# Top-16 attention: the mask moved from VectorE's weights to GpSimd and TensorE, in two phases

**Profile.** How to read it: one execution, slowest core, us unless ns; L and a number is a source line. 1 busy time by engine, 2 the same in 40 slices (tenths; PEclk the granted TensorE clock), 3 DMA queues, 4 the chain that set the end, 5 groups by cost and what they waited for, 6 DMA issues and landing times. The chain is left out here.

```text
span 2978.5 us, 41792 instructions
## 1 busy us (share of the span) xinstructions
PE 2174.8 (73%) x15446; PEld 1311.1 (44%) x15446; DVE 1827.2 (61%) x4730; ACT 1447.9 (49%) x2508; POOL 445.3 (15%) x140
## 2 busy tenths in 40 slices
PE   7755994769936688888376659938699357888883
PEld 5422442424323466766243324424244235667671
DVE  4335862577423899999123467536684229999981
ACT  1332772427624576776123327714376236767661
POOL 1000000000000354444000000000000004444430
PEclk9866997779955799999678769968698558999996
DMA  3024202142022201000001142021320221010000
GB/s 125 6 28 66 39 14 29 30 63 51 2 32 24 44 13 26 14 1 1 5 31 12 21 66 47 6 32 36 64 41 1 33 36 31 14 26 13 1 1 8
DMA packets 31466, 84.47 MB, mean 28 GB/s; under 512 B 6336, under 2 KB 22592, under 8 KB 27840
## 3 DMA queue, kind: packets, MB, share of 16 engines
q1 hardware_dynamic: 31200, 81.00, 15.6%
HBM read 14.47 MB, written 0.52 MB: 5 GB/s over the span
## 5 line engine op out<-in xcount | busy, mean ns | idle before, releaser
L903 DVE TENSOR_REDUCE maxima<-ps 128x1 f32<-128x801 f32 (+2 forms) x592 | 579.0, 1004 | 379.4 <-PE ps L780 177.6
L988 ACT ACTIVATE shared<-ps 128x512 f32<-128x512 f32 (+1 forms) x960 | 521.0, 595 | 213.0 <-PE ps L829 211.1
L1086 PE MATMUL ps<-shared,values 128*32 128x128 f32 (+1 forms) x3328 | 401.4, 279 | 2.9 <-ACT heads_out L1204 2.2
L1086 PEld LDWEIGHTS ps<-shared,values 128*32 128x32 f32 (+1 forms) x3328 | 362.5, 113 | 32.5 <-issue 26.3
L1238 POOL TENSOR_TENSOR shared<-shared,ctx 128x1601 f32<-128x1601 f32 x64 | 212.5, 3320 | 1050.6 <-DVE ctx L1144 1050.6
L847 PE MATMUL ps<-shared,values 128*32 128x256 f32 (+1 forms) x3840 | 315.7, 402 | 0.6 <-ACT shared L988 0.6
L780 PE MATMUL ps<-k_room,q_stack 96*128 96x512 bf16 (+2 forms) x768 | 221.2, 384 | 113.8 <-PEq L557 100.0
L1125 DVE MAX8 normed<-ctx 128x8 f32<-128x100 f32 (+1 forms) x1024 | 241.8, 315 | 52.8 <-ACT ctx L1210 52.7
L1064 PE MATMUL ps<-ident,shared 128*128 128x128 f32 x1536 | 210.7, 291 | 69.2 <-ACT shared L1193 59.6
L829 PE MATMUL ps<-q_stack,k_room 99*128 99x256 bf16 (+1 forms) x1504 | 249.7, 292 | 2.0 <-ACT shared L988 1.7
L961 ACT COPY neg_rows<-ps 24x128 bf16<-24x128 bf16 x80 | 20.2, 252 | 431.5 <-PE ps L805 428.7
(11 more groups left out here) (230 smaller groups left out, 3288.9 us busy)
## 6 DMA issues: line engine op xcount, KB each, us to landing
k_room<-k_room SPq DMA_DIRECT2D x80, 300.2 KB
q_stack<-scratch SPq DMA_DIRECT2D x108, 128.0 KB
k_room<-k_parts SPq DMA_DIRECT2D x120, 100.1 KB
weights<-in_weights SPq DMA_DIRECT2D x1, 5187.0 KB, 17.2
shared<-shared SPq DMA_DIRECT2D x16, 300.2 KB
k_room<-k_room SPq DMA_DIRECT2D x12, 384.0 KB
ctx<-in_ctx SPq DMA_DIRECT2D x2, 1601.0 KB, 7.4
shared<-in_rope SPq DMA_DIRECT2D x2, 1601.0 KB, 6.9
```

Of the source, the lines that this page charges most:

```text
L903: dve.tensor_reduce(dst, src, AX.X, ALU.max).then_inc(max_done, 1)
L988: e = act.activation(probs[n % 4][0:rows, 2 * hp:2 * hp + 2, :], src, ACT.Exp, scale=SCALE)
L1086: mm = pe.matmul(ps[32 * j:32 * j + 32, 6, qt * P:(qt + 1) * P], values[0:rows, b * CTX_TILES + t, h * VH:h * VH + 32], probs_t[i % 2][0:r ...
```

**Old kernel.**

- median of three runs: 2969.84 us
- span of the profiled execution: 2978.5 us
- busy over the span: PE, DVE, ACT, POOL: 2174.8, 1827.2, 1447.9, 445.3 us
- busy from 1180 to 1400 us (inside the top-16 attention): PE, DVE, ACT, POOL: 188.21, 218.35, 150.87, 105.17 us of 220
- the same, 2530 to 2800 us, second pass: 230.76, 267.70, 188.11, 130.81 us of 270
- granted TensorE clock in these two stretches: 0.95, 0.96
- L1155, one instruction: shortest, median, longest of 16: 226, 2120, 2689 ns
- chain that ended last: PE, DVE and issue at 0% each: it ends within the last step

**Task.**

```python
def _topk_cross_attn(h, ctx, w_q, b_q, w_kv, b_kv, w_co, b_co):
    ...
    scores = jnp.einsum('bqhd,bkhd->bhqk', q, k) / jnp.sqrt(jnp.float32(D)).astype(h.dtype)
    top_s, top_i = jax.lax.top_k(scores, TOPK)          # TOPK = 16, H = 16 heads, D = 8
    attn = jax.nn.softmax(top_s, axis=-1)
    v_bh = jnp.transpose(v, (0, 2, 1, 3))
    vg = jnp.take_along_axis(v_bh[:, :, None, :, :], top_i[..., None], axis=3)
    o = jnp.einsum('bhqk,bhqkd->bqhd', attn, vg).reshape(B, L, C)
    return o @ w_co + b_co
```

**Modification.** VectorE's groups are now neighbouring keys instead of every sixteenth, and its steps for the previous tile are set between the groups of the next. It no longer compares all keys: it counts among the 128 candidates, the eighth of each group with weight two. GpSimd writes a bf16 mask, 0 or -32768, for each tile into a buffer of the unit; the second mask buffer lies over the first part of the weights, which are loaded again at the end. Nine slots after a unit's tiles began, TensorE makes its scores again, transposed, four heads and 128 keys at a time in thirteen steps, and adds the mask with a matmul against a bf16 identity. ScalarE takes the exponentials into SBUF, and TensorE multiplies them with the values. Each query's maximum goes into the matmul as three extra bf16 rows. The old fp32 transposes and their copies are gone.

```diff
+MASKED = -32768.0
...
+    tops = sb("tops", [P, 2, 8, TOPK])
+    count_w = sb("count_w", [P, 8 * 16])
+    MASK_ROW = CTX + 1
+    MASK_OVER = 4 * MASK_ROW
+    mask = [v.bitcast(BF16).rearrange("p (r n) -> p r n", r=8) for v in (shared[:, 0:MASK_OVER], weights[:, 0:MASK_OVER])]
+    probs_b = [part(MASK_OVER + GROUP * TOK * i, [GROUP, TOK]) for i in range(3)]
...
+                dve.memset(count_w[:, :], 1.0).then_inc(ones_set, 1)
+                dve.wait_ge(ones_set, 1)
+                dve.memset(count_w[:, 7::8], 2.0)
...
+                sp.wait_ge(weights_loaded, 16)
...
+        bounds = [CTX * c // parts for c in range(parts + 1)]
...
+        kept = [ctx[:, 0, :], ctx[:, 1, :], scratch[:, 0:CTX]]
         candidates = [normed[:, 8 * parts * i:8 * parts * (i + 1)] for i in range(2)]
...
+        rest16 = normed[:, 16 * parts:24 * parts]
+        counts = normed[:, 24 * parts:24 * parts + total]
+        most = maxima[:, 0, 0:units]
+        counted_out = tmp_a[:, 0:8 * parts]
+        def first_slot(n):
+            return 8 * (n // tiles) + 9 + 8 * (n % tiles) // tiles
+        def steps_of(i):
+            return [n for n in range(steps) if first_slot(n) == i]
...
+                def rows_out(u):
+                    b, g = u // GROUPS, u % GROUPS
+                    sp.wait_ge(rows_ready, u + 1)
+                    for qt in range(2):
+                        sp.dma_start(q_stack[96:99, 4 * g:4 * g + 4, b * TOK + qt * P:b * TOK + (qt + 1) * P],
+                                     neg_rows[u % 2][12 * qt:12 * qt + 12, :]).then_inc(neg_loaded[u % 2], 16)
...
+                sp.wait_ge(st_ready, 2 * steps)
+                sp.dma_start(weights[:, 0:MASK_OVER], weights_in[:, 0:MASK_OVER]).then_inc(weights_loaded, 16)
...
+                def turn_maxima(u):
+                    pe.wait_ge(neg_ready, u + 1)
+                    if u >= 1:
+                        pe.wait_ge(rows_ready, u)
+                    if u >= 2:
+                        pe.wait_ge(normalised, u - 1)
+                    pe.transpose(ps[0:24, 7, 0:P // 2].bitcast(BF16),
+                                 neg_parts[:, u % 2, :, :, :].rearrange("p a b c -> p (a b c)"),
+                                 ident16[:, :]).then_inc(neg_turned, 1)
+                def scores_t(n):
+                    u, t = n // tiles, n % tiles
+                    b, g, slot = u // GROUPS, u % GROUPS, u % 3
+                    rows = tile_rows(t)
+                    if t == 0:
+                        pe.wait_ge(masked, 8 * (u + 1))
+                        pe.wait_ge(neg_loaded[u % 2], 32 * (u // 2 + 1))
+                    for hp in range(2):
+                        if n >= 1:
+                            pe.wait_ge(exp_done, 2 * n - 1 + hp)
+                        for i in range(2):
+                            j = 2 * hp + i
+                            pe.matmul(ps[0:rows, 4 + hp, i * TOK:(i + 1) * TOK],
+                                      k_stack[slot][0:MAX_ROWS, j, t * P:t * P + rows],
+                                      q_stack[0:MAX_ROWS, 4 * g + j, b * TOK:(b + 1) * TOK], start=True, stop=False)
+                            for qt in range(2):
+                                mm = pe.matmul(ps[0:rows, 4 + hp, i * TOK + qt * P:i * TOK + (qt + 1) * P],
+                                               mask[u % 2][:, 2 * j + qt, t * P:t * P + rows], ident16[:, :],
+                                               start=False, stop=(qt == 1))
+                        mm.then_inc(st_ready, 1)
...
+                def weighted(n):
+                    u, t = n // tiles, n % tiles
+                    b, g = u // GROUPS, u % GROUPS
+                    rows = tile_rows(t)
+                    pe.wait_ge(exp_done, 2 * (n + 1))
...
+                    for j in range(4):
+                        mm = pe.matmul(ps[32 * j:32 * j + 32, 6, 0:TOK],
+                                       values[0:rows, b * tiles + t, (4 * g + j) * VH:(4 * g + j) * VH + 32],
+                                       probs_b[n % 3][0:rows, j, :], start=(t == 0), stop=(t == tiles - 1))
                     mm.then_inc(pv_done, 1)
...
                 score_tile(0)
...
+                for i in range(total + 9):
                     if i + 1 < total:
                         score_tile(i + 1)
...
+                    if i % 8 == 1 and i > 8:
+                        turn_maxima(i // 8 - 1)
+                    if i == total + 2:
+                        turn_counts()
+                    for n in steps_of(i):
+                        scores_t(n)
+                        if n >= 2:
+                            weighted(n - 2)
+                        if n >= tiles and n % tiles == 4:
+                            turn_heads(n // tiles - 1)
+                for n in (steps - 2, steps - 1):
+                    weighted(n)
+                turn_heads(units - 1)
...
             @block.vector
             def _(dve):
...
+                def group(i, c):
+                    if c == 0:
+                        dve.wait_ge(copied, i + 1)
+                        if i >= 2:
+                            dve.wait_ge(counted, i - 1)
+                    m = dve.max(candidates[i % 2][:, 8 * c:8 * c + 8], kept[i % 3][:, bounds[c]:bounds[c + 1]])
+                    if c == parts - 1:
+                        m.then_inc(grouped, 1)
+                def top_of(i):
+                    return tops[:, (i // 8) % 2, i % 8, :]
+                def first_eight(i):
+                    dve.wait_ge(grouped, i + 1)
+                    if i >= 16 and i % 8 == 0:
+                        dve.wait_ge(neg_ready, i // 8 - 1)
+                        dve.wait_ge(masked, i - 8)
+                    dve.max(top_of(i)[:, 0:8], candidates[i % 2]).then_inc(top_a, 1)
+                def take_eight(i):
+                    dve.wait_ge(top_a, i + 1)
+                    if i >= 1:
+                        dve.wait_ge(top_b, i)
+                    dve.match_replace(rest16, top_of(i)[:, 0:8], candidates[i % 2], LOW).then_inc(taken, 1)
...
+                def last_eight(i):
+                    dve.wait_ge(taken, i + 1)
+                    dve.max(top_of(i)[:, 8:16], rest16).then_inc(top_b, 1)
...
+                def count(i):
+                    dve.wait_ge(top_b, i + 1)
+                    if i >= 1:
+                        dve.wait_ge(counted, i)
+                    dve.scalar_tensor_tensor(counted_out, candidates[i % 2], top_of(i)[:, TOPK - 1:TOPK], count_w[:, :],
+                                             ALU.is_ge, ALU.mult, accum_out=counts[:, i:i + 1]).then_inc(counted, 1)
...
+                def split_maxima(u):
...
+                    m = tops[:, u % 2, :, 0].rearrange("p (j t) -> p t j", t=2)
+                    rest = neg_f[:, :].rearrange("p (t j) -> p t j", t=2)
+                    dve.tensor_scalar(parts_[:, :, 0, :], m, -1.0, None, ALU.mult).then_inc(small, 1)
+                    dve.wait_ge(small, k + 1)
+                    dve.scalar_tensor_tensor(rest, m, -1.0, parts_[:, :, 0, :], ALU.mult, ALU.subtract) \
+                        .then_inc(small, 1)
+                    dve.wait_ge(small, k + 2)
+                    dve.tensor_copy(parts_[:, :, 1, :], rest).then_inc(small, 1)
+                    dve.wait_ge(small, k + 3)
+                    dve.tensor_tensor(parts_[:, :, 2, :], rest, parts_[:, :, 1, :], ALU.subtract).then_inc(neg_ready, 1)
...
                     dve.wait_ge(o_turned, u + 1)
...
+                    got = ps[:, 7, TOK:2 * TOK].rearrange("p (t j c) -> p t j c", t=2, j=GROUP)
+                    dve.reciprocal(sums_inv[:, :, :], got[:, :, :, HD]).then_inc(inverted, 1)
+                    dve.wait_ge(inverted, u + 1)
                     dst = attn_tok[:, b, :, 32 * g:32 * g + 32].rearrange("p t (j d) -> p t j d", j=GROUP)
...
                     dve.tensor_tensor(dst, got[:, :, :, 0:HD], inv, ALU.mult).then_inc(normalised, 1)
                 for i in range(total + 1):
...
+                    for c in range(parts):
+                        if i < total:
+                            group(i, c)
+                        if i >= 1:
+                            if c == 1:
+                                first_eight(i - 1)
+                            if c == 3:
+                                take_eight(i - 1)
+                            if c == 5:
+                                last_eight(i - 1)
+                            if c == 7 and i % 8 == 0:
+                                split_maxima(i // 8 - 1)
+                            if c == 9:
+                                count(i - 1)
+                    if i % 8 == 5 and i >= 21:
+                        heads_to_tokens(i // 8 - 2)
...
+                def keep(i):
+                    act.wait_ge(s_ready, i + 1)
+                    if i >= 3:
+                        act.wait_ge(masked, i - 2)
+                    act.copy(kept[i % 3], scores).then_inc(copied, 1)
...
```

(154 more changed lines are left out.)

**Estimate beforehand.** A chain through VectorE and GpSimd bounds each tile: 3.4 us plus a 2.2 us mask, 5.6 against 6.41, saving 104 us. With 15 us saved at unit ends and 34 us lost in exposed steps: 2880 us, range 2750 to 2990.

**Outcome.** The edit cost 4.2% of the run time.

The change makes the kernel slower: 3099.01 us in the median of four runs (3093.37 to 3102.8) against 2971.39 us in four runs of the kernel before. The ratio of the runs is 1.0421 (95% interval 1.0397 to 1.0445). The forecast was 2880 us, in a range of 2750 to 2990.

What follows compares the result with a forecast made beforehand.

Steps and rivals of the forecast that it cites:

- the size of the mask: GpSimd's one-input mask in each tile of the top-16 attention: estimated 2.2 us, against 3.0 to 3.3 for its two-input pass.
- case for a loss: Strongest way to the other side: GpSimd's mask takes 3.6 us, a tile 7.0 us, the kernel 3065 us; slower had chance 0.16.
- The wait: VectorE's two-input count waits until GpSimd's mask ends, as L1155 seemed to: 0.22 us in cross attention, 1.99 beside GpSimd's product.
- The other term of the chain: VectorE's steps added to the mask in each tile: twelve groups 2.16, three small steps 0.7, handover and count 0.5: 3.4 us.
- Unit ends: L1155, now reading PSUM, saves about 1 us in each of 16 units after the new split: 15 us.
- The exposed steps: Each pass ends with thirteen exposed TensorE steps of about 1.6 us, some 17 us more than before: 34 us.
- not the limit: TensorE's steps in the main loop fit under VectorE: 0.57 us weighted, as much for scores, 0.8 for masks.

**Why the prediction was wrong.**

- **Main cause.** The changed stage is slower because GpSimd's new mask takes 5.70 us a tile and VectorE's two-input count over the 128 candidates, issued 0.5 us after the mask's start, is held for most of it: 3.85 us instead of 0.34. Bound, mask, count and the next bound became one chain of 7.07 us where VectorE alone needed 6.41 before. Each half was taken away by itself. With the count reading one tensor instead of two, and the mask as it was, the kernel took 2931.36 us, 168 us less. With the count as it was, and the mask cut to 618 of the 1601 keys (2.36 us), it took 2723.49 us. Both are faster than the 2972.49 us of the kernel before on the same chip.
- **The step that failed: the size of the mask.** The forecast added 3.4 us of VectorE's steps to the mask's length. For the mask it read GpSimd's old two-input product (3.0 to 3.3 us) and assumed that one input is cheaper: 2.2 us. It took 5.70. With eight forms tried in turn, a one-input pass with one operation took 4.25 to 4.33 us, with two operations 5.62 to 5.70, and a two-input subtract 2.86. The assumption had the wrong sign. The forecast's case for a loss, a mask of 3.6 us, a tile of 7.0 and 3065 us in all, named this cause. That its tile is so near to the measured 7.07 is luck: with the real mask the same sum gives 9.1 us a tile and about 3330 us.
- **The wait was foreseen, its length was not.** The forecast had the count wait until GpSimd is done. It read this from two 64-element instructions of the kernel before, one of 0.22 us in another layer and one of 1.99 us beside GpSimd; the former reads PSUM, so they differ in more than GpSimd. The new count does wait in every tile that has a mask under way. The Trainium skill, in "SBUF — State Buffer", "Who interferes with whom", says that a VectorE instruction with two SBUF inputs contends with a GpSimd instruction that reads SBUF, and one with a single input, outside the faster two-port modes, does not. The trace agrees for the count: 3.85 us with two inputs, 0.33 with one, under the same mask. But the count was through 4.27 us after the mask's start (1301.12 to 1305.39), 1.4 us before the mask's end, and with the mask of 2.36 us it was hardly held at all (0.45 us).
- **The other term of the chain was too long.** VectorE's steps beside the mask were put at 3.4 us. With 7.07 us between masks and the count through after 4.27, 2.8 us are left. The contiguous groups took 0.167 us, not 0.18. This error and the shorter wait made the loss smaller: 4.27 + 2.8 us stand where 5.70 + 3.4 would have.
- **Unit ends had the wrong sign.** Once in each unit VectorE normalises the outputs of a finished unit and, new with the change, splits the maxima of a unit's eight tiles into three bf16 parts. The normalisation, now read from PSUM, takes 224 ns instead of 1988, as expected; that it now comes late in the mask, after the count, may have a part in this and wasn't separated. But the split, which the forecast left less than 1 us, waits for the mask to end: 5.57 us for eight elements. A unit end now costs 2.6 us for the split and 0.4 for the normalisation (masks 9.65 and 7.44 us apart instead of 7.07). In the kernel before it cost 2.2 to 2.8 us (compares 8.6 to 9.2 us apart instead of 6.41). So it is a little dearer, where a gain of 1 us was forecast.
- **The exposed steps came out in sum.** After the last mask nothing hides TensorE's thirteen steps of the last unit. From the start of the last full pass over the keys to the stage's end it takes 37.8 us (1448.18 to 1485.99), against 20.6 before (1407.64 to 1428.19): 17 us a pass, as forecast. The steps are 1.57 us apart, as estimated, but for the first two, which are 2.8 us apart, and for a pause behind them in which TensorE turns the counts. The 9.2 us before them, in which the last mask runs and the split's cast waits for it (5.49 us), were not in the forecast's list.
- **The books balance.** Masks are 7.38 us apart on average over the first pass (983.19 to 1448.18, 63 gaps), the compares of before 6.66 (988.08 to 1407.64): 45.4 us, of which the longer tile of 7.07 instead of 6.41 makes 42. With 17.3 us at the end and a start that is 3.4 us shorter (8.0 us to the first mask, 11.4 to the first compare), that is the pass's 59.3 us.
- **TensorE and ScalarE were not the limit**, as forecast: VectorE was busy or held for 419.1 of the 420 us from 1020 to 1440, so TensorE's lower granted clock there (0.74, against 0.95 from 1180 to 1400 before) did not set the time either. They are the next limit: with the mask over 618 keys, masks came 3.64 us apart in the first unit, before TensorE's thirteen steps begin, but 4.5 us on average, as VectorE then waited for copies of the scores.

**What to carry to other kernels.**

Before work is moved to GpSimd, look for the same instruction form in a trace, or time it: a form's cost does not follow from the number of its inputs. And look at what VectorE issues while it runs: a tiny two-input instruction, or a scalar operation or cast on a few elements, can stand for most or all of the length of GpSimd's, and if GpSimd then waits for VectorE, the two engines' times add up. Giving such an instruction one input was worth 168 us here, in a run that left out the double weight of the count.

**What the runs showed of the hardware.**

- GpSimd needs on average 3.56 ns a key for a one-input pass with two operations (5.70 us for 1601), 2.7 with one (4.25 and 4.33 us), and 1.79 for a two-input subtract (2.86 us). The Trainium skill, "GPSIMD Engine Reference", "Performance versus the Vector engine", gives 1.8 cycles of 1.2 GHz an element as the best case of a tight loop, and about 2.6 for a two-input add. From the first, an estimate for 1601 keys is 2.4 us, little more than half of the shortest one-input form here (4.25 us); the two-input subtract, at 2.1 such cycles, is below the page's 2.6.
- The hold does not always last as long as GpSimd's instruction. The two-input count was through 4.27 us into a mask of 5.70, and under the two-input subtract of 2.86 us only at its end. The split's scalar operation and the cast read one SBUF tensor each and waited to the very end of a 5.70 us mask: 5.57 us, and 5.49 at the end of the pass (from 1448.42). Beside GpSimd passes over fewer keys both were let go early: with 618 keys (2.36 us) the count took 0.45 us and the scalar operation 0.65, with 801 keys (2.98 us) 0.59 and 0.80. The Trainium skill, "SBUF — State Buffer", "SBUF: two separate sides", speaks of the second one as fully blocked until the first finishes. The scalar operation and the cast agree beside the mask over 1601 keys; the count does not, and beside the passes over fewer keys none does. What sets the moment was not tried, nor was why these two one-input instructions wait at all and the one-input count does not.
- VectorE's eight-largest over 100 keys takes 0.167 us of its queue on neighbouring keys and 0.232 us on every sixteenth.
